# Layer 0 of a two-layer transformer kernel: the spread between token tiles, and the gated products' banks in the other order

### What is the reference?

```python
q = l2_normalize(to_heads(rms_norm(xn @ wq.T, q_norm_w)))   # 4 heads of 256
gq = silu(W0 @ q); hq = W2 @ q                              # 512 each, by head
o = W1 @ (gq * hq)
shared = (xn @ Ws[0].T + xn @ Ws[1].T + bs[0] + bs[1]) / 2
x = x + o + (xn + routed + shared)                          # routed: top 2 of 16 experts
```

### What does the change do?

The spread moves up: after the lengths comes one token tile, then the spread, then the last two token tiles, then the gated steps; VectorE follows the same order. The gated steps begin with the pair pbH0/pbH1 instead of pbH2/pbH3, so the eighth uses pbH2/pbH3; the first waits for all four query products, and the wait for the token tiles moves to the second. The queries of the next chunk wait for one z product fewer. ScalarE runs a Silu on a single element right behind the square roots of the lengths, and a Sqrt on a single element behind the last Silu of a chunk, which place the table loads there. `wait(e, sem, v)` waits only for v above 0.

```diff
     def queries(ch):
         for i in range(4):
             wait(e, K.a_q, ch * 4 + i - 1)
-            wait(e, K.v_z, 8 * ch)
+            wait(e, K.v_z, 8 * ch - 1)
...
     def fast(ch):
         for s in range(8):
             h = s // 2
-            H = (2, 3) if s % 2 == 0 else (0, 1)
-            e.wait_ge(K.v_qw, ch * 4 + (4 if s else 1))
+            H = (0, 1) if s % 2 == 0 else (2, 3)
             if s == 0:
+                e.wait_ge(K.v_qw, ch * 4 + 4)
+            if s == 1:
                 wait(e, K.v_tk, 4 * ch)
...
         if ch:
-            for t in range(1, 4):
-                token(4 * ch - 4 + t)
+            token(4 * ch - 3)
         spread(ch)
+        if ch:
+            token(4 * ch - 2)
+            token(4 * ch - 1)
         fast(ch)
...
         e.activation(out=K.sr[:, :, 4:5], in_=S[:, :, 4:5], func=AF.Sqrt, bias=K.cbias[:, 1:2], scale=1.0 / 1024).then_inc(K.a_sr, 1)
+        e.activation(out=K.st6[:, 0, 0:1], in_=K.cbias[:, 0:1], func=AF.Silu)
         for s in range(8):
             e.wait_ge(K.p_f, ch * 8 + s + 1)
             wait(e, K.v_z, ch * 8 + s - 1)
-            e.activation(out=K.sg[:, s % 2, :], in_=K.pbH[2 if s % 2 == 0 else 0][:], func=AF.Silu).then_inc(K.a_sg, 1)
+            e.activation(out=K.sg[:, s % 2, :], in_=K.pbH[0 if s % 2 == 0 else 2][:], func=AF.Silu).then_inc(K.a_sg, 1)
+        if ch + 1 < NCH:
+            e.activation(out=K.st6[:, 0, 1:2], in_=K.cbias[:, 0:1], func=AF.Sqrt)
...
# VectorE
         if ch:
-            for t in range(1, 4):
-                token(4 * ch - 4 + t)
+            token(4 * ch - 3)
         for h in range(4):
             e.wait_ge(K.p_bc, ch * 4 + h + 1)
             q = K.qw[:, 2 * h:2 * h + 2, :]
             e.tensor_tensor(out=q, in0=q, in1=K.pb[h][:].unsqueeze(1).to_broadcast([128, 2, 512]), op=ALU.mult).then_inc(K.v_qw, 1)
-        wait(e, K.p_tk, 4 * ch)
+        if ch:
+            token(4 * ch - 2)
+            token(4 * ch - 1)
```

More of the change, by code:

```diff
@@ L701, in dve_layer0 @@
             e.wait_ge(K.p_h, ch * 8 + s + 1)
-            e.tensor_tensor(out=K.z[:, 2 * s:2 * s + 2, :].rearrange("p a b -> p (a b)"), in0=K.sg[:, s % 2, :], in1=K.pbH[3 if s % 2 == 0 else 1][:],
+            e.tensor_tensor(out=K.z[:, 2 * s:2 * s + 2, :].rearrange("p a b -> p (a b)"), in0=K.sg[:, s % 2, :], in1=K.pbH[1 if s % 2 == 0 else 3][:],
                             op=ALU.mult).then_inc(K.v_z, 1)
```

### What does the profiler show before the change?

The page is one execution under the profiler, slowest core; times in us unless marked ns, Lnnn a source line. Parts: engine busy times, 40 slices in busy tenths (PEclk is TensorE's granted clock), DMA queues, the critical chain, the costliest instruction groups (busy, mean ns, idle before and its releaser), DMA issues.

```text
span 2545.2 us, 57768 instructions; the slowest of 8 cores (2505.7 to 2545.2 us)
## 1 busy us (share of the span) xinstructions
PE 2090.3 (82%) x20706; PEld 1289.0 (51%) x20706; DVE 916.1 (36%) x2029; ACT 1525.3 (60%) x1595; POOL 602.0 (24%) x702
## 2 busy tenths in 40 slices
PE   0227999999858999847788888888889999999988
PEld 0223444444324445423366666656666666666667
DVE  3335333333312321169853332222223333333323
ACT  1454333333102222246639999999999999999973
POOL 2331111111034444243222222121212212111100
PEclk9999999999969999979999999999999999999999
DMA  9666888887596777479851111121112122221235
GB/s 191 229 222 81 124 139 135 141 145 145 126 304 200 236 223 210 149 243 281 288 133 41 43 46 46 41 60 33 49 35 86 52 76 85 76 68 56 64 105 179
DMA packets 148732, 330.10 MB, mean 130 GB/s; under 512 B 25815, under 2 KB 74967, under 8 KB 144622
## 3 DMA queue, kind: packets, MB, share of 16 engines
q0 software_dynamic: 36224, 124.93, 25.3%
q1 hardware_dynamic: 100718, 180.51, 22.7%
q10 hardware_dynamic: 11520, 20.98, 2.2%
HBM read 396.56 MB, written 117.51 MB: 202 GB/s over the span
## 4 chain that ended last, share of the span: by engine, by line
PE 68%; DMA 10%; DVE 6%; issue 6%; ACT 6%; DVEq 3%; SPq 1%; POOL 0%; ACTq 0%; POOLq 0%
PE pbH L1188 10%; PE pbH L1233 10%; PE pbH L1246 9%; PE pbH L758 8%; PE pbH L1206 5%; PE pbH L1218 5%; DMA wsl<-wb,widx 5%; PE pbH L575 4%; PE pbH L615 4%; DMA xt<-x 4%; PE pbH L604 4%; ACT sexp L1299 3%; PE pbH L619 2%; DVE qw L697 1%; PE pbH L1192 1%
## 5 line engine op out<-in xcount | busy, mean ns | idle before, releaser
L1299 ACT ACTIVATE sexp<-pbH,ebs 128x1024 bf16<-128x1024 f32 x1024 | 1071.8, 1116 | 118.6 <-PE pbH L1233 95.3
L1246 PE MATMUL pbH<-va,sexp 128*128 128x65 bf16 x8192 | 342.6, 194 | 21.6 <-DVE att L1366 14.7
L1233 PE MATMUL pbH<-qx,kx 64*128 64x512 bf16 x2048 | 326.1, 386 | 36.1 <-ACT sexp L1299 34.6
L1246 PEld LDWEIGHTS pbH<-va,sexp 128*128 128x128 bf16 x8192 | 316.1, 98 | 54.1 <-issue 43.3
L758 PE MATMUL pbH<-wsl,xgT 128*128 128x512 bf16 x1280 | 303.6, 392 | 40.9 <-DMA wsl<-wb,widx 34.9
L1188 PE MATMUL pbH<-xn,wqk_b 128*128 128x256 bf16 x2048 | 264.9, 272 | 27.8 <-issue 21.1
L771 ACT CAST yb<-pbH 128x1024 bf16<-128x1024 f32 x80 | 81.0, 1012 | 330.7 <-PE pbH L758 327.8
L1188 PEld LDWEIGHTS pbH<-xn,wqk_b 128*128 128x128 bf16 x2048 | 181.9, 97 | 148.8 <-issue 130.3
L758 PEld LDWEIGHTS pbH<-wsl,xgT 128*128 128x128 bf16 x1280 | 125.1, 101 | 186.3 <-issue 62.1
L1107 POOL TENSOR_TENSOR sqs<-kx 128x256 bf16<-128x256 bf16 x128 | 78.4, 612 | 542.5 <-DVE kx L1312 540.7
L785 DVE COPY xgT<-pbH 128x1024 bf16<-128x1024 bf16 x80 | 55.4, 692 | 296.4 <-PE pbH L745 290.6
(11 more groups left out here) (200 smaller groups left out, 2591.7 us busy)
## 6 DMA issues: line engine op xcount, KB each, us to landing
xt<-x SPq DMA_DIRECT2D x64, 512.0 KB, 8.2
wb<-Wr POOLq DMA_DIRECT2D x16, 2048.0 KB
yd<-yb ACTq DMA_DIRECT2D x80, 256.0 KB
x1d<-xt SPq DMA_DIRECT2D x32, 512.0 KB, 19.2
x1p<-x1d SPq DMA_DIRECT2D x32, 512.0 KB
x1f<-x1r SPq DMA_DIRECT2D x32, 512.0 KB, 4.7
xr<-x1f SPq DMA_DIRECT2D x64, 256.0 KB
out<-xo SPq DMA_DIRECT2D x64, 256.0 KB, 2.3
```

What stands on the lines that cost most here:

```text
L1233: m = e.matmul(out=K.pb[2 * (t % 3) + half][:], lhsT=K.kx[rows, u % 2, lay, jb * 128:(jb + 1) * 128], rhs=K.qx[rows, u % 2, lay, c * TC:(c ...
L1246: m = e.matmul(out=K.pb[6][:, i * 66:i * 66 + 65], lhsT=K.sexp[:, t % 4, half * 512 + i * 128:half * 512 + (i + 1) * 128], rhs=K.va[:, (u ...
L1299: e.activation(out=K.sexp[:, t % 4, :], in_=K.pbH[t % 3][:, 0:1024], func=AF.Exp, bias=K.ebs[:, u % 2, 4 * h + c:4 * h + c + 1]).then_inc( ...
```

### What were the times without the change?

| what | value |
|---|---|
| time, median of 3 | 2540.35 us (2536.22 to 2550.83) |
| the profiled execution's own time | 2546.82 us |
| its span on the slowest core (core 7) | 2545.2 us |
| spans of the 8 cores | 2505.7 to 2545.2 us |
| granted TensorE clock, mean of each core | 0.968 to 0.974 |
| layer 0's chunks in the span | about 190 to 694 us |
| TensorE busy, 310 to 372 us | 55.66 of 62 us |
| mean DMA share, 310 to 372 us | 0.84 |

### What was expected?

TensorE was taken as the bound in layer 0's chunks; 23.7 and 13.0 us of rests saved, less about 1.9 us in chunk 0, gave -34.8 us and a forecast of 2506 us, range 2496 to 2520.

### Did it help?

The kernel now needs 1.6% less time.

The changed kernel takes 2500.17 us (median) against 2540.12 us for the kernel before, measured together; the ratio is 0.9839 with a 95% interval of 0.982 to 0.9859. That is 41 us less (0.0161 x 2540), between 36 and 46.

The account below looks back on a forecast made before the run.

Parts of the forecast that it names:

- The rests: Layer 0 chunks with a previous chunk: TensorE's three standstills (1.98, 1.40, 1.85 us) vanish, saving 23.7 + 13.0 us.
- The table loads: ScalarE, early table load and Silu load ahead of the first gated step: idle there, counted as nothing.
- the pace of the kernel before: Layer 0's gated steps: keep 13.10 us for seven, set by the loop through ScalarE and VectorE.
- The strongest way to be wrong: TensorE without rests is granted less clock: 41 us in all over eight chunks, time about 2546 us.
- The stretch by which the forecast priced a busier TensorE: 650 to 660 us: granted clock 0.66 on average, losing 3.4 us; one and a half more such stretches per chunk.
- Chunk 0: Layer 0's first chunk, without tokens to hide behind: first gated step, 1.89 us, waits for all four products, about +1.9 us.
- The sum: Whole change: 23.7 and 13.0 us saved, about 1.9 us lost in chunk 0, together -34.8 us.
- The DMA: Weight casts run closer together and could delay the x tiles; no size given.

### Why was the prediction right, and where it was wrong?

The main cause: in each of layer 0's chunks of 512 tokens with a predecessor, TensorE, the bound, stood still three times, 1.98 us for the first query product, 1.40 us for the other three, and 1.85 us for the last gated product. The change hides all three, seven times, 36.6 us of the measured 41 us; about 5 us more come from a clock that no longer falls at the rests. A chunk in which the clock does not fall takes 53.8 us instead of 59.2.

- **The rests.** It was forecast that all three vanish, for 23.7 + 13.0 us. The trace of the changed kernel has no rest in these chunks, and TensorE's idle time before the gated matmuls is 6.4 instead of 24.7 us. With only the bank order and its waits put back, rests of 2.0 and 1.85 us return and a chunk takes 57.3 us (2529.5 us, against 2547.4 for the kernel before on that chip). With only the spread put back behind the token tiles, one rest of 5.3 us returns and a chunk takes 61.3 us (2558.9 us on the same chip). So the bank order gains nothing alone: it needs all four query products before the first gated step, and only the two token tiles behind the spread make room for them.

- **The table loads.** The early loads stood in the forecast sum with nothing, since ScalarE is idle there. They cost nothing, but what they save was not seen. With the single-element Silu and Sqrt taken out of the changed kernel a chunk takes 55.1 instead of 53.8 us (ratio to the kernel before 0.9883 instead of 0.9839), as TensorE waits 1.37 us at the third gated step. In the kernel before, that load hid behind the wait for the other query products: the first gated step ends at 592.67 us, the next begins at 594.07, and between them runs

```profile
591.94 1.28 ACT L669 ACT_TABLE_LOAD   x1 [19.76 <-PE pbH L604]
```

Taking that wait away without loading early would have laid it bare. The forecast took the gated steps at the pace of the kernel before, 13.10 us for seven, which holds only with the load out of their way. The Trainium skill, "ScalarE: Activation LUTs", "What ACT_TABLE_LOAD costs", gives about 1283 ns for a load, and the trace agrees (1.28 us). The same section of the Trainium skill adds a drain of about 1.38 us to each switch. Here the first Silu begins right behind the load (load from 514.57 to 515.85 us, Silu at 515.87), and a chunk loses 1.3 us in all, so such a drain does not show, and the measurement decides.

- **The clock was forecast in the wrong direction.** The strongest way to be wrong was said to be that TensorE, without rests, is granted less clock, up to 2546 us. It is the other way round. In the kernel before the granted clock fell in 30 of 48 chunks, and 15 of them were about 2 us longer; in the changed kernel it fell in none. With the kernel before unchanged but for unused matmuls in the rests, it fell in none either, no chunk was long, and layer 0 took 5.5 us less (one profiled execution of each; the whole time, at a ratio of 0.9961 to 1.0014, does not resolve it). With one rest of 5.3 us in each chunk, all 48 were about 2 us longer, and the clock behind the rest was 0.50, the lower of the two levels, 1.2 of 2.4 GHz. The stretch by which the forecast priced a busier TensorE, 0.66 from 650 to 660 us, itself lay behind a rest:

```profile
650.00 2.38 PE L604 MATMUL pbH<-qw,w_b 128*128 128x512 bf16 x8 [1.98 <-DVE qw L697]
653.28 15.16 PE L604 MATMUL pbH<-qw,w_b 128*128 128x512 bf16 x56 [0.90 <-DVE qw L697]
```

The Trainium skill, "TensorE: Matmul & The Clock Gate", "What's actually happening", says that the throttled state is the default and that activity releases it; by this the filled rests should keep the clock up, and the trace agrees.

- **Chunk 0.** It has no token tiles to hide behind, and was forecast to lose 1.9 us, the length of its first gated step at full clock, as that step now waits for all four query products. It lost about 2.9: the time from its lengths product to the next grew from 50.5 to 51.6 us (medians of the cores) although the rest at its end, 1.85 us, went. Kernel before, then changed kernel, slowest core of each:

```profile
229.43 2.39 PE L590 MATMUL pbH<-diag,onesb 128*128 128x512 bf16 x4 [4.63 <-DVE diag L689]
232.36 3.09 PE L604 MATMUL pbH<-qw,w_b 128*128 128x512 bf16 x8 [0.55 <-DVE qw L697]
235.75 1.89 PE L604 MATMUL pbH<-qw,w_b 128*128 128x512 bf16 x8 [0.31 <-DVE qw L697]
238.16 11.09 PE L604 MATMUL pbH<-qw,w_b 128*128 128x512 bf16 x48 [0.52 <-DVE z L702]
```
```profile
231.83 2.39 PE L590 MATMUL pbH<-diag,onesb 128*128 128x512 bf16 x4 [4.55 <-DVE diag L695]
238.16 16.50 PE L605 MATMUL pbH<-qw,w_b 128*128 128x512 bf16 x64 [3.94 <-DVE qw L702]
```
```profile
234.00:242.00 8.00, 4.06 (x11) 1.45 (x11) 4.17 (x5) 1.02 (x1) 0.00 (x0) 0.52 0.78 67
```

Before, the second gated step began 3.93 us behind the spread, with the first already done; it and the rest took 13.50 us. Changed, the first begins 3.94 us behind the spread, and all eight take 16.50. The difference of 3.0 us is one step at the lower clock: before, chunk 0's first step took 3.09 us, not 1.89, and in the changed kernel the clock is 0.52 from 234 to 242 us, when the first matmuls of these steps run. The term was mis-sized by the clock.

- **The sum.** -36.6 us of rests, -5.5 us of clock (from the run with the rests filled), +2.9 us in chunk 0, and -0.8 us as the gated steps of a chunk take 14.88 instead of 1.89 + 13.10 us, seven times: -40.0 us, of the 40.6 us that layer 0 lost. 0.6 us stay open. The forecast of -34.8 us lacked the clock, and had 1 us too little for chunk 0.

- **The DMA.** It was named as a risk that the weight casts run closer together and delay tiles of x. The mean DMA share of the chunks rose (0.63 to 0.86 over 300 to 640 us in the eight cores before, 0.90 to 0.95 over 300 to 590 us after), and in the profiled execution VectorE waited for no tile of x in these chunks, in any core. One such wait, 13.9 us, came in one core of the run without the single-element activations; whether the changed kernel meets it in other executions is not shown.

### What carries over to other kernels?

Look for independent work that can stand between a short product and its consumer, and ask which buffers that order needs: here two reorderings were worth 41 us together with early table loads, the spread and the early loads without the banks 16 us of it, and the banks without the spread, with the early loads, a loss of 12 us (by the ratios 0.9938 and 1.0048). When a wait is taken away, look at what it hid: a table load that begins with its first user is on the path even on an engine that was idle for 17 us, and one element ahead of time moves it off. Short rests of TensorE can cost more than their length (here about 5 us on top of 37), so rests are worth closing even in a stage that is 90% busy.

### What did the runs show of the hardware?

- With rests of 1.98, 1.40 and 1.85 us within some 20 us, and dense matmuls between, the granted clock fell in 30 of 48 chunks; 15 of them were about 2 us longer, the other 15 only 0.3 to 0.6 us. With two rests, of 2.0 and 1.85 us, it fell in 15 of 48, and all 15 were at least 1.6 us longer; with one rest of 5.3 us in 48 of 48; with matmuls whose result nobody reads in the places of the three rests, in none. That useless work on the bound engine made layer 0 5.5 us shorter was not expected.
- Which of the chunks is hit differs between cores that run the same program: before, the clock fell in three to five of six, and one to three of six were about 2 us longer.
